# An attention layer and a mixture of experts on eight cores: where four kinds of step stand in the order of work

## The chip, the cores and the metric

The kernel runs on all 8 cores of one Trainium2 chip, the same program on each, and nothing is exchanged between the cores. The metric is the device time of the slowest core in microseconds. Engines are called as in the profile: PE (TensorE, matmuls; PEld are its weight loads), ACT (ScalarE), DVE (VectorE), POOL (GpSimd) and SP (SyncE). POOL and SP also issue the DMAs.

## The reference

The input x has the shape 4 x 4096 x 1024. One layer is computed, with layer norms after each half:

```
Q, gate = x @ Wq + bq        (1024 columns and one gate per head); K, V likewise
Q, K    = rmsnorm over the 64 channels of each of 16 heads
out     = softmax(Q K^T / 8) V * sigmoid(gate) ; out @ Wo + bo
x1      = layernorm(x + out)
shared  = (silu(x1 @ ws_gate) * (x1 @ ws_up)) @ ws_down
scores  = sigmoid(x1 @ gate_w^T); the two best of 16 experts, weights normalised, times 2.5
routed  = sum over both of weight * (silu(x1 @ w_gate[e]) * (x1 @ w_up[e])) @ w_down[e]
y       = layernorm(x1 + routed + shared)
```

Each core computes 2048 query rows of one batch entry and for them the keys and values of all 4096 rows.

## The kernel before

**Lists of steps.** The order of work is written out at the top of the file as two lists, `ATT` and `FFN`. Every engine walks through both and executes its own part of each step, so the order of a list is the order on each engine. Engines wait for each other by semaphores and never overtake within an engine.

**First projections** (`prolog_steps`, line 58). The input comes transposed in 8 tiles `xT` of 512 rows. For the first pair of heads PE computes per tile the keys, for the first four tiles the queries (`kq`, L539, 8 matmuls of 512 columns into one bank), the gates of those tiles (`gate`, L594) and the values (`vp`, L577, 32 matmuls of 128 columns). DVE evacuates keys and queries with the bias (`kqe`, L666), squares them (L671), and PE sums the squares per head (`ss`, L552), which DVE adds into `stats`. When all are in, ACT computes 1/sqrt as Ln and Exp (`rstd`, L617 and L623), PE spreads it over the channels (`bc`, L562) and DVE multiplies keys and queries by it (L691). Then attention starts.

**Attention** (`attention_steps`, line 117). There are 8 head pairs, each with 4 query blocks of 512 and 32 key tiles of 128, which makes 1024 iterations n. Step `s` of an iteration is two matmuls side by side on the upper and lower half of PE's rows, one per head (L487, L490), then ACT takes the exponential of 128 x 1024 scores (L611). Step `pv` multiplies four iterations' worth of exponentials by the values (L513, L515), three iterations behind. In the gaps of every second iteration stand the projections of the next pair (`pair_pieces`, line 95), evenly spread. At the end of a query block come `oev`, `epi1`, `inv` and `epi2`: the block is copied, its denominators are inverted, and it is gated and written to `OgT` (L740, L745, L747). POOL loads the weights of the pair after next (`wload`) and copies the experts' weights to `w16` in HBM as bf16.

**Output projection and first norm** (`ln1_pieces`, line 177). For each of 16 tiles of 128 rows: `wo` (L841, two halves of 8 matmuls), `p1` adds it to x, `st` takes the statistics, `sr` is 1/sqrt on ACT, `xb` writes normalised rows `x2b` (L898), which SP stores to `xrow`, `xt` transposes them (L852), `xe` copies them to `x2T` (L903), `sc` and `se` give the router's logits. In the last pair, a query block's four tiles are placed in the gaps after that block's `epi2`. What is left of three blocks is drained after the last iteration, the fourth block's tiles go into `ffn_steps`.

**Banks.** `psP` has two banks of PSUM for everything beside scores and outputs: long uses alternate, a short use inside a long one takes the other bank. Who uses which is fixed by `psp_uses` (line 235) from the lists.

**Shared and routed units** (`ffn_steps`, line 207). 8 shared units of 256 rows, then 32 routed ones: 16 that hold two gathered tiles of 128 rows, 16 that hold one. These stand so that every second of them is, with this data, mostly empty (its indices are out of bounds and nothing is moved). Unit k has `gu` (L1196: gate half, then up half, 64 matmuls; Silu on ACT L1245, product on DVE L1268) and `dn` (L1221, one matmul group per half tile into `psOa` or `psOb`); `dn` of k-1 follows `gu` of k. DVE adds the shared results (L1289), ACT evacuates routed ones (L1253). `xg` (L1207) transposes gathered rows. The routing, parts `r0` to `r9`, `rm` and `rt`, is a long chain of small DVE operations, placed by `ROUTE_AT` at units 3 to 7.

**POOL's order in the routed units** (`ffn_pool`, line 1336): per unit it issues the gather of the next unit's weights (3.1 MB, L1307, four slots), the scatter of finished rows (L1331) and the gather of the next unit's rows (L1322, four buffers):

```python
            for b in range(NB + 3):
                if b + 1 < NB:
                    fetch_weights(p, b + 1, last)
                if b >= 3:
                    send_rows(p, b - 3, last)
                if b + 1 < NB:
                    fetch_rows(p, b + 1, last)
```

**End** (`final_dve`, `final_act`). For each of 16 tiles DVE adds the two gathered expert outputs with their weights (L1353, L1356), ACT squares with a row sum (L1378), DVE makes mean and variance in four operations of one column (L1364 to L1370), ACT takes Ln and Exp of it and normalises (L1386, L1388), SP stores.

## Time and profile before

| | us |
|---|---|
| median of 3 runs (lowest, highest) | 1890.49 (1853.88, 2097.6) |
| the profiled execution | 1846.35 |
| its span, slowest core (core 3); the others | 1844.8; 1826.2 to 1842.6 |
| busy PE / ACT / DVE / POOL | 1599.9 / 1259.9 / 715.6 / 284.6 |
| chain that ended last, share of the span | PE 70%, DMA 10%, DVE 8%, issue 6%, ACT 4% |
| of it, gathered rows `xg` on their way | 9% |

The page gives busy times over the span. PE and ACT are near full in about 100 to 1090 us (the page's slices 3 to 24); behind it the slices differ, and PE's granted clock (1.00 is 2.4 GHz) drops in several of them. So stages have to be read one by one. Busy time of matmuls is modelled: a group of matmuls ends a little after its last one has passed.

### The profile page before, as it was taken

What the parts mean: (1) busy time and instruction counts of PE and PEld (TensorE: products, weight loads), DVE (VectorE), ACT (ScalarE), POOL (GpSimd) and SP (SyncE); (2) the same over time, 40 slices, a digit from 0 to 9 for tenths busy, and PEclk for the clock granted to TensorE, in tenths of its full rate; (3) what the DMA queues carried; (4) which work ended last, traced back from release to release, by engine and by line L of the source; (5) the groups of instructions that cost most, each with busy time, mean ns of one, the idle gap of its engine ahead of it and who ended that gap; (6) DMA issues with size and microseconds to landing.
All of it is one profiled execution on the core that took longest, in us unless ns stands there. A gap on an engine that the chain in (4) does not pass through costs nothing.

```text
span 1844.8 us, 37825 instructions; the slowest of 8 cores (1826.2 to 1844.8 us)
## 1 busy us (share of the span) xinstructions
PE 1599.9 (87%) x13220; PEld 788.8 (43%) x13220; DVE 715.6 (39%) x1198; ACT 1259.9 (68%) x1319; POOL 284.6 (15%) x239
## 2 busy tenths in 40 slices
PE   4799999999999999999999987995886998887740
PEld 2333433433433433433443442332564666666530
DVE  3434334334334444444444332445546221211137
ACT  0089999999999999999999998880110122222238
POOL 2010010010010010010000017314311334333310
PEclk9999999999999999999999999997998999989875
DMA  9699089079069069159200049000002999965446
GB/s 155 93 100 101 2 95 104 4 89 105 10 82 110 13 75 107 22 65 109 29 2 1 2 96 213 24 13 32 21 7 88 331 323 327 320 202 208 171 156 250
DMA packets 74356, 196.28 MB, mean 106 GB/s; under 512 B 9390, under 2 KB 44590, under 8 KB 70084
## 3 DMA queue, kind: packets, MB, share of 16 engines
q0 software_dynamic: 61760, 163.19, 47.7%
q1 hardware_dynamic: 12420, 30.68, 4.8%
q8 instruction: 119, 1.95, 0.4%
q14 instruction: 57, 0.47, 0.1%
HBM read 273.09 MB, written 75.50 MB: 189 GB/s over the span
## 4 chain that ended last, share of the span: by engine, by line
PE 70%; DMA 10%; DVE 8%; issue 6%; ACT 4%; POOL 1%; DVEq 0%; SPq 0%; ACTq 0%; POOLq 0%
PE psS L487 13%; PE psOb L513 11%; PE psOa L513 11%; PE psP L539 9%; DMA xg<-xrow,gix 9%; PE psP L577 7%; PE psS L1196 5%; PE psP L841 3%; PE psOa L1221 2%; PE psOb L1221 2%; ACT Pring L611 2%; PE psP L562 1%; DVE Ob_sb L713 1%; PE psP L552 1%; DMA bvb<-bv_bc 1%
## 5 line engine op out<-in xcount | busy, mean ns | idle before, releaser
L611 ACT ACTIVATE Pring<-psS,ecol 128x1024 bf16<-128x1024 f32 x1024 | 1092.1, 1116 | 54.8 <-PE psS L490 50.8
L487 PE MATMUL psS<-Q_sb,K_sb 64*128 64x512 bf16 x1024 | 391.3, 383 | 11.4 <-ACT Pring L611 11.2
L490 PE MATMUL psS<-Q_sb,K_sb 64*128 64x512 bf16 x1024 | 391.8, 383 | 0.0
L513 PE MATMUL psOa<-Pring,Vp 64*128 64x512 bf16 x1024 | 263.7, 378 | 12.6 <-DVE Ob_sb L713 11.2
L515 PE MATMUL psOb<-Pring,Vp 64*128 64x512 bf16 x1024 | 264.2, 378 | 0.0
L515 PE MATMUL psOa<-Pring,Vp 64*128 64x512 bf16 x1024 | 262.1, 376 | 0.0
L513 PE MATMUL psOb<-Pring,Vp 64*128 64x512 bf16 x1024 | 262.0, 376 | 0.0
L539 PE MATMUL psP<-xT,W_p 128*128 128x512 bf16 x768 | 227.4, 387 | 6.6 <-DVE Gq_sb L740 3.5
L487 PEld LDWEIGHTS psS<-Q_sb,K_sb 64*128 64x128 bf16 x1024 | 95.4, 93 | 233.0 <-issue 161.7
L1196 PE MATMUL psS<-xgT,WS 128*128 128x256 bf16 (+1 forms) x2048 | 174.9, 246 | 0.0
L1196 PEld LDWEIGHTS psS<-xgT,WS 128*128 128x128 bf16 x2048 | 159.5, 98 | 19.3 <-issue 1.1
L577 PE MATMUL psP<-W_p,xT 128*128 128x128 bf16 x2048 | 153.8, 220 | 7.0 <-DVE Gq_sb L740 4.0
L577 PEld LDWEIGHTS psP<-W_p,xT 128*128 128x128 bf16 x2048 | 119.7, 98 | 81.8 <-issue 74.1
L1268 DVE TENSOR_TENSOR hbuf<-psS,sil 128x1024 bf16<-128x1024 f32 (+1 forms) x40 | 40.5, 1012 | 271.2 <-PE psS L1196 271.2
L1253 ACT ACTIVATE eo<-psOa 128x512 bf16<-128x512 f32 x48 | 28.7, 597 | 168.9 <-PE psOa L1221 168.9
L513 PEld LDWEIGHTS psOa<-Pring,Vp 64*128 64x128 bf16 x1024 | 96.6, 94 | 102.5 <-issue 23.3
L1245 ACT ACTIVATE sil<-psS 128x1024 bf16<-128x1024 f32 (+1 forms) x40 | 34.1, 853 | 147.5 <-PE psS L1196 147.4
L513 PEld LDWEIGHTS psOb<-Pring,Vp 64*128 64x128 bf16 x1024 | 96.5, 94 | 89.0 <-issue 0.8
L684 DVE SCALAR_TENSOR_TENSOR stats<-psP,stats 24x512 f32<-24x512 f32 x88 | 59.6, 677 | 183.7 <-PE psP L552 183.6
L539 PEld LDWEIGHTS psP<-xT,W_p 128*128 128x128 bf16 x768 | 60.7, 98 | 153.3 <-issue 116.8
L779 POOL DMA_DIRECT2D W_p<-wqkv x6 | 3.4, 562 | 757.0 <-PE psP L577 672.4
L515 PEld LDWEIGHTS psOb<-Pring,Vp 64*128 64x128 bf16 x1024 | 96.6, 94 | 0.0
(198 smaller groups left out, 1837.8 us busy)
## 6 DMA issues: line engine op xcount, KB each, us to landing
w<-w_gate POOLq DMA_DIRECT2D x16, 1024.0 KB, 52.4
w<-w_up POOLq DMA_DIRECT2D x16, 1024.0 KB, 51.5
w<-w_down POOLq DMA_DIRECT2D x16, 1024.0 KB, 51.5
xT<-xTc POOLq DMA_DIRECT2D x8, 1024.0 KB, 38.3
xacc<-xkv SPq DMA_DIRECT2D x16, 512.0 KB, 27.0
y<-xacc SPq DMA_DIRECT2D x16, 512.0 KB, 2.7
W_p<-wqkv POOLq DMA_DIRECT2D x8, 768.0 KB, 7.4
xrow<-x2b SPq DMA_DIRECT2D x16, 256.0 KB, 2.0
```

The lines of the kernel that those rows point to most:

```text
L487: t.matmul(psS[:, buf * 1024:buf * 1024 + 512], K_sb[wb][0:64, kof:kof + 128], Q_sb[wb][0:64, qof:qof + 512], start=True, stop=True, tile_ ...
L490: t.matmul(psS[:, buf * 1024 + 512:buf * 1024 + 1024], K_sb[wb][64:128, kof:kof + 128], Q_sb[wb][64:128, qof:qof + 512], start=True, stop= ...
L513: t.matmul(low[:], Vp[wb][0:64, lv:lv + 128], Pring[0:64, lp:lp + 512], start=begin, stop=end, tile_position=(0, 0))
L515: t.matmul(high[:], Vp[wb][64:128, hv:hv + 128], Pring[64:128, hp:hp + 512], start=begin, stop=end, tile_position=(64, 0)).then_inc(pv_don ...
L539: mm = t.matmul(X, W_p[:, woff + d * 128:woff + (d + 1) * 128], xT[:, tcx * 4096 + d * 512:tcx * 4096 + (d + 1) * 512], start=(d == 0), st ...
L577: mm = t.matmul(X[:, q * 128:(q + 1) * 128], xT[:, tb * 4096 + d * 512 + q * 128: tb * 4096 + d * 512 + (q + 1) * 128], W_p[:, woff + d * ...
L611: s.activation(Pring[:, slot * 1024:(slot + 1) * 1024], psS[:, buf * 1024:(buf + 1) * 1024], AF.Exp, bias=ecol[:], scale=0.125).then_inc(e ...
L684: v.scalar_tensor_tensor(stats[:], X[0:24, :], 1.0 / HD, stats[:], ALU.mult, ALU.add).then_inc(psp_free[b], 1)
L841: mm = t.matmul(X, OgT[:, d * NQ + g * 128:d * NQ + (g + 1) * 128], Wo_s[:, d * D + hh * 512:d * D + (hh + 1) * 512], start=(d == 0), stop ...
L1196: mm = t.matmul(psS[:, part * 1024 + mc * n:part * 1024 + (mc + 1) * n], W[:, at:at + 128], rows, start=(d == 0), stop=(d == DC - 1))
L1221: mm = t.matmul(psE[hh][:], hbuf[k % 2][:, mc * n + tl * 128:mc * n + (tl + 1) * 128], W[:, at:at + 512], start=(mc == 0), stop=(mc == 3))
L1268: v.tensor_tensor(hbuf[k % 2][:, 0:4 * n], psS[:, 1024:1024 + 4 * n], sil[k % 2][:, 0:4 * n], ALU.mult).then_inc(h_done, 1)
```

## The change

It has five parts. (1) The first projections become `prolog_piece(tc, part)`, four parts per input tile. After tile 0 and the keys of tile 1 the attention of the first pair begins, and one part stands before each of the first 27 iterations; `rstd` is computed per tile (8 times), `bc` follows one tile later, the four gates go together at tile 4. The second pair's projections start at iteration 27 and are spread over the 51 gaps left. The first weights are loaded in three pieces, and `ne24` and `eg_b` (for `bc` and `epi2`) ahead of input tiles 1 to 7. (2) `ln1_pieces` is one list for all 16 tiles, with `sr` and `xb` of a tile earlier in it; a tile's `wo` is held back until its block is ready. (3) What is left of it, and the last block's `epi1`, `inv`, `epi2`, is merged into `ffn_steps`, with a credit of 1.7 (1.3 from unit 2 on) per group of 8 `gu` matmuls or per `dn` group. Routing parts move to behind `dn`, up to one unit earlier. (4) Rows are gathered two units ahead and before the weights, with 8 buffers. (5) The last statistics, Ln and Exp are taken for two tiles at once. The computation itself is the same. `epilogue_pe` and `epilogue_dve` hold the old code of `epi1`, `inv` and `epi2`. In the diff, unchanged bodies and renamings are left out.

```diff
+def prolog_piece(tc, part):
+
+    keys = [("kq", 0, tc, d) for d in range(DC)]
+    queries = [("kq", 0, 8 + tc, d) for d in range(DC)] if tc < NQC else []
+    values = [("vp", 0, tc, h) for h in range(8)]
+    if part == 0:
+        out = keys + [("kqe", 0, tc)]
+        if tc >= 1:
+            out += [("bc", 0, tc - 1)]
+        if 1 <= tc <= NQC:
+            out += [("bc", 0, 7 + tc)]
+    elif part == 1:
+        out = queries
+        if queries:
+            out.insert(5, ("ss", 0, tc))
+            out.append(("kqe", 0, 8 + tc))
+        if tc == NQC:
+            out = [("gate", 0, i) for i in range(NQC)]
+    elif part == 2:
+        out = values[:4]
+        out.insert(3, ("ss", 0, 8 + tc if queries else tc))
+        out.append(("rstd", 0, tc))
+    else:
+        out = values[4:] + [("vpe", 0, tc)]
+    return out
...
+FIRST = 4 * NXC - 5
...
-def attention_steps():
-
+def attention_steps(rest):
+
+    for part in range(4):
+        yield from prolog_piece(0, part)
+    yield from prolog_piece(1, 0)
     yield ("s", 0)
-    pieces, chunks, mapping, sent, ended, outproj = [], 0, 0, 0, [], []
+    pieces, chunks, mapping, sent, ended, ready = [], 0, 0, 0, [], 0
+    outproj = list(ln1_pieces())
     for n in range(NIT + LAG):
+        if n < FIRST:
+            yield from prolog_piece((n + 1) // 4 + 1, (n + 1) % 4)
+        if n == FIRST:
+            yield ("bc", 0, NXC - 1)
+            yield ("wload", 2)
         if n + 1 < NIT:
             yield ("s", n + 1)
-        if n % 128 == 0 and n // 128 + 1 < NP:
-            pieces, chunks = list(pair_pieces(n // 128 + 1)), 4 * CHUNKS
+        if n == FIRST or n and n % 128 == 0 and n // 128 + 1 < NP:
+            pieces, chunks = list(pair_pieces(n // 128 + 1)), (128 - n % 128 + 1) // 2
         m, t = n - LAG, n % 32
...
+                    ready += 4
             yield from now
             cost = 0.0
-            while outproj and cost + outproj[0][0] < 0.9:
+            while cost + outproj[0][0] < 0.9 and (outproj[0][1][0] != "wo" or outproj[0][1][1] < ready):
...
-    yield ("epi1", NIT // 32 - 1)
-    yield ("inv", NIT // 32 - 1)
-    yield ("epi2", NIT // 32 - 1)
-    for _, step in outproj:
-        yield step
-
-
+    rest += outproj
...
+def ln1_pieces():
+
+    for i in range(NT + 3):
+        if i < NT:
+            yield 0.43, ("wo", i, 0, 0)
+            yield 0.43, ("wo", i, 0, 1)
+        if 0 <= i - 1 < NT:
+            yield 1.0 if i == NT else 0.0, ("sr", i - 1)
+        if 0 <= i - 3:
+            yield 1.5 if i == NT + 2 else 0.45, ("sc", i - 3)
+            yield 0.0, ("se", i - 3)
+        if i < NT:
+            yield 0.43, ("wo", i, 0, 2)
+            yield 0.43, ("wo", i, 0, 3)
+            yield 0.0, ("p1", i, 0)
+        if 0 <= i - 1 < NT:
+            yield 0.0, ("xb", i - 1)
+        if i < NT:
+            yield 0.43, ("wo", i, 1, 0)
+            yield 0.43, ("wo", i, 1, 1)
+        if 0 <= i - 2 < NT:
+            yield 2.0 if i == NT + 1 else 0.5, ("xt", i - 2)
+            yield 0.0, ("xe", i - 2)
+        if i < NT:
+            yield 0.43, ("wo", i, 1, 2)
+            yield 0.43, ("wo", i, 1, 3)
+            yield 0.0, ("p1", i, 1)
             yield 0.0, ("st", i)
...
+def up_steps(k):
+    for part in range(2):
+        for mc in range(4):
+            yield ("gu", k, part, mc)
+        yield ("h" if part else "silu", k)
+def down_steps(k):
+    for i in range((FIRST_Q[k + 1] - FIRST_Q[k])):
+        yield ("dn", k, i)
+def gathered_steps(k):
+    if NSH <= k < NU:
+        for h in range(len(UNITS[k - NSH][1])):
+            yield ("xg", k - NSH, h)
+MERGED = 2
+AFTER_DOWN = {1: (("r0",), ("r1",)), 2: (("rm",), ("r2",), ("r3",)), 3: (("r4",), ("r5",), ("r6",)),
+              4: (("r7",), ("r9",))}
+def ffn_steps(rest):
+    blk = NIT // 32 - 1
+    yield ("epi1", blk)
+    yield ("inv", blk)
+    credit, epi = 0.0, 4
+    for k in range(MERGED):
+        steps = list(up_steps(k)) + (list(down_steps(k - 1)) if k else [])
+        for step in steps:
+            yield step
+            if step[0] not in ("gu", "dn"):
+                continue
+            epi -= 1
+            if epi == 0:
+                yield ("epi2", blk)
+            credit += 1.7
+            while rest and rest[0][0] <= credit and (
+                    epi <= 0 or rest[0][1][0] != "wo" or rest[0][1][1] < NT - 4):
+                cost, piece = rest.pop(0)
+                credit -= cost
+                yield piece
+    for k in range(MERGED, NU):
+        for step in up_steps(k):
+            yield step
+            if rest and step[0] == "gu":
+                credit += 1.3
+                while rest and rest[0][0] <= credit:
+                    cost, piece = rest.pop(0)
+                    credit -= cost
+                    yield piece
+            if step == ("gu", NSH - 2, 1, 0):
+                yield ("rt",)
+                yield ("r8",)
+        if k >= NSH:
+            yield from gathered_steps(k + 1)
+        yield from down_steps(k - 1)
+        yield from AFTER_DOWN.get(k - 1, ())
+        if k == NSH - 1:
+            yield from gathered_steps(k + 1)
+        assert k > MERGED or not rest
+    yield from down_steps(NU - 1)
...
-        xg = [T(f"xg{i}", (128, D), BF16, B0 + i * 2 * KB) for i in range(4)]
+        xg = [T(f"xg{i}", (128, D), BF16, (B0, C0 + 32 * KB)[i // 4] + i * 2 * KB) for i in range(8)]
...
-            g.dma_start(out=W_p[:, 0:3 * D], in_=wqkv[0]).then_inc(w_in[0], 16)
+            g.dma_start(out=W_p[:, D:2 * D], in_=wqkv[0][:, D:2 * D]).then_inc(w0_in[1], 16)
             g.dma_start(out=xT[:, 0:DC * 512], in_=xTc[0]).then_inc(x_in[0], 16)
+            g.dma_start(out=W_p[:, 0:D], in_=wqkv[0][:, 0:D]).then_inc(w0_in[0], 16)
+            g.dma_start(out=W_p[:, 2 * D:3 * D], in_=wqkv[0][:, 2 * D:3 * D]).then_inc(w0_in[2], 16)
             g.dma_start(out=sel[:], in_=sel_d).then_inc(set0_in, 16)
             g.dma_start(out=Wg_s[:], in_=wg_r).then_inc(set0_in, 16)
+            g.dma_start(out=ne24[:], in_=ne24_d).then_inc(set1_in, 16)
+            g.dma_start(out=eg_b[:], in_=eg_d).then_inc(set1_in, 16)
             for tc in range(1, NXC):
                 g.dma_start(out=xT[:, tc * DC * 512:(tc + 1) * DC * 512],
                             in_=xTc[tc]).then_inc(x_in[tc], 16)
-            g.dma_start(out=ne24[:], in_=ne24_d).then_inc(set1_in, 16)
-            g.dma_start(out=eg_b[:], in_=eg_d).then_inc(set1_in, 16)
...
-                    psp_end(g, ("bc", 0, 11) if c == 2 else ("vp", c - 2, 7))
+                    psp_end(g, ("vp", c - 2, 7))
...
-                    psp_evacuated(s, SS_AT[12 * c + 11])
+                    r = LAST_RSTD[step][1]
+                    psp_evacuated(s, LAST_SS[step][0])
                     s.activation(lnst[:], stats[:], AF.Ln).then_inc(rstd_ln, 1)
-                    s.wait_ge(rstd_ln, c + 1)
-                    if c == 0:
+                    s.wait_ge(rstd_ln, r + 1)
+                    if r == 0:
                         s.wait_ge(consts_set, 3)
                     else:
-                        after_norm(s, c - 1, 11)
+                        psp_evacuated(s, LAST_BC[step][0])
...
-                if q >= 4:
-                    psp_end(p, ("xg",) + TILES[q - 4][0:2])
-                p.indirect_dma_start(out=xg[q % 4][:], out_offset=None, in_=xrow,
+                if q >= 8:
+                    psp_end(p, ("xg",) + TILES[q - 8][0:2])
...
+            fetch_rows(p, 1, last)
             for b in range(NB + 3):
+                if b + 2 < NB:
+                    fetch_rows(p, b + 2, last)
                 if b + 1 < NB:
                     fetch_weights(p, b + 1, last)
                 if b >= 3:
                     send_rows(p, b - 3, last)
-                if b + 1 < NB:
-                    fetch_rows(p, b + 1, last)
...
-                if i >= 1:
-                    g = i - 1
-
-                    v.wait_ge(sq2_op, g + 1)
-                    v.wait_ge(sum_op, 2 * g + 2)
-                    v.tensor_scalar(mvc(g, 2), mvc(g, 0), -1.0 / D, None, ALU.mult).then_inc(st2_op, 1)
-                    v.tensor_scalar(mvc(g, 3), mvc(g, 1), 1.0 / D, EPS_LN, ALU.mult,
+                if i >= 2 and i % 2 == 0:
+                    k = i // 2 - 1
+                    v.wait_ge(sq2_op, i)
+                    v.wait_ge(sum_op, 2 * i)
+                    v.tensor_scalar(fin_stat(k, 2), fin_stat(k, 0), -1.0 / D, None,
+                                    ALU.mult).then_inc(st2_op, 1)
+                    v.tensor_scalar(fin_stat(k, 3), fin_stat(k, 1), 1.0 / D, EPS_LN, ALU.mult,
                                     ALU.add).then_inc(st2_op, 1)
...
-            for i in range(NT + 1):
+            for i in range(NT + 2):
                 if i < NT:
                     s.wait_ge(sum_op, 2 * i + 2)
                     if i >= 1:
                         s.wait_ge(sq2_op, i)
                     s.activation(sqj[:], xacc[i][:], AF.Square, accum_out=mvc(i, 1)).then_inc(sq2_op, 1)
-                if i >= 1:
-                    g = i - 1
-                    s.wait_ge(st2_op, 4 * g + 4)
-                    s.activation(mvc(g, 5), mvc(g, 3), AF.Ln).then_inc(rs2_op, 1)
-                    s.wait_ge(rs2_op, 3 * g + 1)
-                    s.activation(mvc(g, 6), mvc(g, 5), AF.Exp, scale=-0.5).then_inc(rs2_op, 1)
-                    s.wait_ge(rs2_op, 3 * g + 2)
+                if i >= 2:
+                    g, k = i - 2, (i - 2) // 2
+                    if g % 2 == 0:
+                        s.wait_ge(st2_op, 4 * k + 4)
+                        s.activation(fin_stat(k, 5), fin_stat(k, 3), AF.Ln).then_inc(rs2_op, 1)
+                        s.wait_ge(rs2_op, 4 * k + 1)
+                        s.activation(fin_stat(k, 6), fin_stat(k, 5), AF.Exp, scale=-0.5).then_inc(rs2_op, 1)
+                    s.wait_ge(rs2_op, 4 * k + 2 + g % 2)
```

## Rows read from the trace of the kernel before

**Rows 1.** Table by stretches: length, busy time (instructions), granted clock, DMA share, GB/s.
```profile
21.70:95.10 73.40, 56.45 (x409) 28.60 (x409) 37.39 (x59) 6.53 (x8) 0.00 (x0) 0.92 0.72 114
95.10:236.80 141.70, 139.11 (x1134) 56.27 (x1133) 52.90 (x84) 137.95 (x131) 7.29 (x9) 0.98 0.61 66
...
1242.90:1429.90 187.00, 137.01 (x985) 88.36 (x982) 103.96 (x205) 21.24 (x34) 43.28 (x16) 0.88 0.10 36
1429.90:1645.90 216.00, 199.29 (x1634) 145.22 (x1633) 44.53 (x55) 55.13 (x81) 79.83 (x79) 0.98 0.94 309
1645.90:1777.50 131.60, 99.77 (x1187) 76.54 (x1184) 19.40 (x29) 27.79 (x47) 43.65 (x43) 0.88 0.45 167
...
1500.00:1615.60 115.60, 103.07 (x823) 73.48 (x821) 23.14 (x27) 29.62 (x44) 41.79 (x42) 0.99 1.00 323
```

**Rows 2.** Timeline before the first scores: start us, us, engine, line, operation.
```profile
82.39 1.28 ACT L617 ACT_TABLE_LOAD   x1 [22.03 <-DVE stats L684]
...
94.62 0.58 PE L562 MATMUL psP<-rrow,ne_s 128*128 128x512 bf16 x1
95.14 0.60 PE L487 MATMUL psS<-Q_sb,K_sb 64*128 64x512 bf16 x1
```

**Rows 3.** PE in the prologue: a group by line (busy, mean ns, idle), one in time.
```profile
L562 PE MATMUL psP<-rrow,ne_s 128*128 128x512 bf16 x12 | 6.9, 589 | 7.2 <-ACT rrow L623 4.2 <-DVE K_sb L691 2.2 <-DVE Q_sb L691 0.7
...
43.24 3.61 PE L539 MATMUL psP<-xT,W_p 128*128 128x512 bf16 x16 [0.94 <-DVE Vp L697]
```

**Rows 4.** Timeline of DVE, one key tile and its rescale.
```profile
35.57 0.75 DVE L666 TENSOR_SCALAR K_sb<-psP,bk_cs 128x512 bf16<-128x512 f32 x1 [1.34 <-PE psP L539]
36.43 0.43 DVE L671 TENSOR_TENSOR ksq<-K_sb 128x512 bf16<-128x512 bf16 x1
...
86.03 0.69 DVE L691 TENSOR_TENSOR Q_sb<-Q_sb,psP 128x512 bf16<-128x512 bf16 x1 [3.72 <-PE psP L562]
```

**Rows 5.** Waits of PE, 1087 to 1242.9: us in total, times, longest.
```profile
PE psP L852 <- DVE x2b L898: 3.1, 2, 2.0
```

**Rows 6.** PE by line, 1242.9 to 1429.9.
```profile
L1196 PE MATMUL psS<-x2T,WS 128*128 128x256 bf16 x512 | 61.5, 284 | 0.0
L841 PE MATMUL psP<-Wo_s,OgT 128*128 128x512 bf16 x128 | 34.0, 418 | 0.7 <-DVE x2T L903 0.4 <-issue 0.2
```

**Rows 7.** Waits of PE, 1243 to 1293 (first row) and 1293 to 1430.
```profile
PE psP L852 <- DVE x2b L898: 20.7, 6, 7.4
...
PE psOa L1221 <- DVE xacc L1289: 18.5, 7, 8.2
PE psP L852 <- DVE x2b L898: 6.5, 2, 3.7
```

**Rows 8.** Waits of PE, 1430 to 1645 (first row) and 1645 to 1778.
```profile
PE psP L1207 <- DMA xg<-xrow,gix: 16.2, 18, 3.5
...
PE psP L1207 <- DMA xg<-xrow,gix: 31.4, 7, 6.6
```

**Rows 9.** Timeline of POOL: issues of weights, two-tile units, then one-tile units.
```profile
1471.49 0.99 POOL L1307 DMA_INDIRECT WS<-w,wix  x1 [5.29 <-ACT eo L1253]
...
1483.01 0.99 POOL L1307 DMA_INDIRECT WS<-w,wix  x1 [5.37 <-ACT eo L1253]
...
1679.47 1.00 POOL L1307 DMA_INDIRECT WS<-w,wix  x1 [8.97 <-ACT eo L1253]
...
1696.61 1.01 POOL L1307 DMA_INDIRECT WS<-w,wix  x1 [7.79 <-ACT eo L1253]
```

**Rows 10.** Timeline of DVE at the end, one tile.
```profile
1830.27 1.28 DVE L1353 SCALAR_TENSOR_TENSOR xacc<-ga,r,xacc 128x1024 f32<-128x1024 bf16 x1
...
1832.87 0.15 DVE L1364 TENSOR_SCALAR mv<-mv 128x1 f32<-128x1 f32 x1
...
1833.55 1.28 DVE L1353 SCALAR_TENSOR_TENSOR xacc<-ga,r,xacc 128x1024 f32<-128x1024 bf16 x1
```

336 lines of the change are left out of this document (147 added, 189 removed).

## The prediction

> **What bounds the kernel now.** I read the busy times by stage first, then the waits of TensorE (PE), then single stretches. In the table by stage [rows 1] each row is a length, then the engines' busy time, then the granted clock and the DMA share. The reader is to see five different limits. In 21.7 to 95.1 us ScalarE (ACT) works 6.5 us: the projections of the first head pair run alone. In 95.1 to 236.8 PE and ACT are both busy for 138 us or more of 141.7: nothing is to be had there but by giving it less work. In 1242.9 to 1429.9 PE is busy 137 of 187 us at a clock of 0.88. In the units of two tiles (to 1645.9) the DMA queues are full: in 1500 to 1615.6 share 1.00 at 323 GB/s. In the units of one tile (to 1777.5) neither is: PE 99.8 of 131.6, DMA 0.45. At the end DVE and ACT work alone [rows 10].
>
> **Part 1: exponentials start among the first projections.** The serial piece that leaves the path is short and visible: from ACT's table load at 82.39 to the first scores at 95.14 [rows 2], 12.8 us in which PE has twelve small matmuls, at 589 ns each because its clock had dropped, and waits 7.2 us [rows 3]. Projections and attention then share PE, so the new bound is PE's sum, not ACT's. PE's work in the prologue is 56.45 busy [rows 1], less 12 x (0.589 - 0.38) = 2.5 at full clock, less some 2 because a busy group ends 0.17 after its last start (16 matmuls 3.61, or 0.216 from start to start [rows 3]): 52. The 141.7 us of the first pair's 128 iterations stay, in sum: the second pair's projections are squeezed from 64 into 51 gaps, but 101 iterations have them where 128 had, so PE does the same. New waits: (a) ahead of the first scores about 5, since square sums, Ln with its 1.28 table load, Exp and the first rescale follow each other with two pieces of projection to cover them; (b) every fourth iteration the scores need the key tile just projected. VectorE (DVE) takes it in order: evacuation (0.86 to the next op), square 0.43, rescale 0.69 [rows 4], with 0.2 of hand-over 2.2 us after the last key matmul, of which PE fills 0.4 with two rescale matmuls: 1.8, seven times, 12.6. Behind the waiting scores stand the value matmuls of the block, so PE can't fill it. Sum: 21.7 + 52 + 141.7 + 5 + 12.6 = 233.0 against 236.8: **-4**. Seven more pairs of Ln and Exp, of 24 rows each, take ACT at most 14 us; the 27 exponentials of this stretch leave it more than that free, because PE is late. If PE were not, they would be paid. The four gates go together into one iteration (7 us of PE, already in the 52). POOL's constants (416 KB) move ahead of the input tiles; they delay them by under 3 us, and the waits view of this stretch names no input tile as what PE waited for. Wait (b) is shown nowhere before: at least 0, as a rescale could be early, at most 3.5 each (another DVE op of 0.7 and a bank behind it), so the part lies between -17 and +9. I take 1.8, as its three DVE times are all shown.
>
> Scores run on half the rows of PE and projections on all. The first scores start at 95.14, before the full-height matmul of 94.62 to 95.20 has ended [rows 2], and the 141.7 us hold such changes at every gap already, so I add nothing for the 27 new places. The Trainium skill (TensorEngine Tiling (Array Packing), Key Properties) says that changing the tiling mode drains the engine; by that each of 54 changes would wait for the matmul in flight, about the 0.17 that its end lags, and the part would be 9 us dearer. The trace's start ahead of that end speaks against it.
>
> **Part 2: last pair (1087 to 1242.9).** The schedule still places about 8 of 16 output tiles here. What changes is the order: normalised rows are set half a tile before their transpose, and the 3.1 us that PE waits for them [rows 5] should go: **-3** (bounds -3 and +3, the same wait moved). The single long wait, for the first gated block, stays as it is.
>
> **Part 3: norms merged with shared units (1242.9 to 1429.9).** PE's work at full clock: 512 gate/up matmuls of 256 columns at 0.108, 55; 128 of the output projection, 28; 112 down matmuls, 24 (0.216 each); transposes, scores, routing 10: 117 [rows 6]. Today 20.7 + 6.5 = 27.2 us of waits stand before the transposes and 18.5 before down matmuls [rows 7]; the rest of the 187 is the slow clock after them. Between the last tiles' pieces now stand gate/up groups of 8 matmuls (0.9 us), and a tile's rows are set more than half a tile ahead. I leave 10 of the 27. Of the 18.5, caused by routing ops in front of DVE's additions, I leave 8, since the routing steps now follow the additions instead of splitting them. Group starts 4, short waits of down matmuls 3, clock 2: 117 + 27 = 144, so **-43**. Cover: DVE works 104 us in this stage [rows 1], 72% of 144; were it in the way, the waits return. Bounds: 130 (half those waits) and 165 (all 45.7 kept, full clock).
>
> **Part 4: rows two units ahead.** PE waits for gathered rows 16.2 us in the two-tile units and 31.4 in the one-tile ones [rows 8]. There a pair (one with weights, one empty) takes 17.1 us, 1679.47 to 1696.61; a two-tile unit, which does the same work as two of them, took 11.5 where nothing held it, 1471.49 to 1483.01 [rows 9]. The rows now stand before the 3.1 MB of weights in POOL's queue, so their time behind it goes. Late next are those weights: issued when the unit four back has finished, 11.5 of work ahead of use, and needing 3.1 MB at 323 GB/s = 9.7 plus about 2.5 to issue and land: 1 us per pair. So 8 x (11.5 + 1) = 100 for 131.6: -32. In the two-tile units 11.5 is PE's pace, but 4.2 MB at 323 GB/s need 13.0: order doesn't change bytes. Only the start gains: the second unit's rows and weights are asked for before the seventh shared unit is over instead of beside it, and the table of places comes half a unit earlier: -10. Together **-42**; bounds -18 (rival C) and -55 (no wait at all in either).
>
> **Part 5: last statistics in pairs.** DVE's cycle is 3.28 per tile (1830.27 to 1833.55), of which 0.68 are four ops on one column [rows 10]; half of it saved 16 times is 5.4. ACT begins its first normalisation one tile later (3.0), partly behind its table load: **-3**, bounds 0 and -5.
>
> **Sum.** The profiled execution took 1846.35 us, span 1844.8. 1846.35 - 4 - 3 - 43 - 42 - 3 = 1751. The three runs shown lie at 1853.88, 1890.49 and 2097.6, the profiled one below all; the lowest stands 1.0041 above it. I give the time on that scale: **1759**. About 2% (37 us) is what can be told from no change here.
>
> **Rivals.** Times on the same scale.
> A, forecast, chance 0.48.
> B, wait (b) hardly exists because the rescale is done while PE still queues: part 1 gives -17, 1746. For it: DVE is idle half of the prologue [rows 1]. Against: its order is fixed in the code. 0.12.
> C, transfers become the wait in the one-tile units. A pair needs 3.67 MB; in 11.5 us that is 319 GB/s, as much as was ever moved [rows 1], and what is left over from the full queues before comes on top. A pair then takes 14.5: part 4 is -18, 1783. For it: 13.0 per unit right before; against: share 0.45 now. 0.17. The Trainium skill (HBM Reference, Specifications) gives some 358 GB/s per core with both cores of a pair at work: a pair then would need 10.3 us and C would fall away; the trace shows 323.
> D, DVE, in order, holds PE in the merged stage: it ends at 165, 1779. For it: during the 17 us of two gate/up units with eight tiles' norms DVE has nearly as much to do as PE. 0.15.
> F, C and D and +9 in part 1: 1817. 0.04.
> E, **slower**: the two banks of psP hand over in order, four uses per output tile, 31 uses in the merged stage. If each short piece meets a DVE that is at gate/up work, it waits as long as the long single waits before transposes do now (eight of them, the longest 3.7 and 7.4 in the two halves of the stage [rows 7]). At 3.7 the stage is 117 + 115 + 17 = 249, in all 1864 against 1853.88. It beats the gains from (187 + 52 - 134) / 31 = 3.4 us each. 0.04, as it takes the worst wait for the mean.
> That nothing moves (first scores still near 95) is excluded by the order of steps.
>
> **Numbers.** Likeliest 1759. B to C covers 1746 to 1783; with the bounds of each part the range is 1722 to 1814, leaving out E, F and all low ends together. Faster by over 2%: A to D, 0.92; within 2%: F and half of E, 0.06; slower by over 2%: the other half, 0.02.
>
> **What would show it.** First exponential near 36 us; pair one over near 233, PE waits of about 1.8 before every fourth scores (B: none). First routed gate/up matmul 142 to 146 us after the last value matmul; waits before transposes under 12. No wait for xg in the one-tile units, a pair at 12 (C: 14 and over, DMA share 0.8 or more). DVE 3.0 per tile at the end. Wrong would be a first-pair end past 242, a merged stage over 165, or weights waits over 2 us a unit.

## The result and the profile after

The changed kernel takes 1784.9 us in the median of four runs (1767.44 to 1850.36), the kernel before beside it 1883.7. The ratio is 0.947 with a 95% interval of 0.931 to 0.963, so it is faster. I had said 1759 with a range of 1722 to 1814. The lowest run stands 8 us above my number, the median 26. A program on all cores runs in one of two states from execution to execution; the ratio is taken from the faster one, and the profiled execution (1797.25 us) was in the slower, in which one die lags.

Rows of the cores view of the changed kernel: span and mean granted clock, with the medians of the two dies.

```profile
core 1: 1795.7 us, clock 0.967
...
core 4: 1749.3 us, clock 0.973
...
die 0 (median of its cores): 1774.5 us, clock 0.973
die 1 (median of its cores): 1747.1 us, clock 0.974
```

Die 0 is 27 us slower at nearly the same clock, and its core 1 sets the time. I compare the stages on die 1 (cores 4 to 7); whichever die has the shorter spans in a run is called its faster die from here on. The other comes back below. From the page of core 1, busy times and the chain that ended last:

```profile
PE 1592.9 (89%) x13220; PEld 787.2 (44%) x13220; DVE 709.4 (40%) x1166; ACT 1267.3 (71%) x1318; POOL 286.9 (16%) x241
...
PE 79%; DVE 7%; issue 6%; ACT 3%; DMA 3%; DVEq 0%; POOL 0%; ACTq 0%; SPq 0%; another core or an unknown queue 0%; POOLq 0%
```

PE's share of the chain rose from 70% to 79%, that of DMA fell from 10% to 3%: the waits for gathered rows are gone. Busy time hardly moved, the span became shorter around it.

Table by stretches on core 4, columns as in [rows 1]:

```profile
37.00:116.00 79.00, 66.71 (x498) 32.48 (x496) 27.54 (x45) 42.03 (x48) 1.22 (x2) 0.94 0.46 73
116.00:191.80 75.80, 74.31 (x528) 27.05 (x530) 34.40 (x56) 69.69 (x65) 6.07 (x8) 1.00 1.00 109
...
1241.98:1385.20 143.22, 123.09 (x970) 82.48 (x969) 100.89 (x200) 21.12 (x34) 47.63 (x21) 0.98 0.19 66
1385.20:1585.40 200.20, 192.03 (x1635) 144.22 (x1635) 41.98 (x53) 54.52 (x81) 75.26 (x75) 1.00 0.99 334
1585.40:1684.70 99.30, 90.45 (x1185) 73.79 (x1182) 18.73 (x29) 27.35 (x46) 41.13 (x41) 0.97 0.63 222
1684.70:1749.00 64.30, 0.00 (x0) 0.00 (x0) 44.14 (x80) 45.16 (x82) 1.50 (x2) 0.54 0.75 262
```

In the merged stage the granted clock is 0.98 where it was 0.88 [rows 1]; the DMA share is 0.99 for 0.94 in the two-tile units and 0.63 for 0.45 in the one-tile ones.

For comparison I cut every execution at the same events: the 129th exponential (first of pair two), the 897th (first of the last pair), the last exponential, the first routed gate/up matmul, that of the 17th routed unit (the first one-tile unit), the last down matmul, the end. Before: mean of cores 4 to 7. After: the same cores. Again: the changed kernel in a later execution, mean of all eight cores.

| us | before | after | again | change, predicted |
|---|---|---|---|---|
| to the 129th exponential | 236.9 | 234.6 | 233.8 | -2.3, -4 |
| seven pairs to the 897th | 850.6 | 851.5 | 851.1 | +0.9, 0 |
| last pair, to the last exponential | 155.2 | 150.0 | 149.8 | -5.2, -3 |
| to the first routed gate/up | 189.4 | 146.8 | 147.6 | -42.6, -43 |
| two-tile units | 206.0 | 193.4 | 193.4 | -12.6, -10 |
| one-tile units | 131.1 | 106.0 | 108.8 | -25.1, -32 |
| last down matmul to the end | 67.6 | 64.3 | 64.4 | -3.3, -3 |
| span | 1836.8 | 1746.7 | 1749.0 | -90.1, -95 |

The expectations below give the first row of the changed kernel 1 us too low and its last pair 1 us too high, as they were written with the 128th and the 896th exponential in their place (233.6 for 234.6, 151.1 for 150.0; 221.8 for 222.8 after early rescales). The table and the text count them alike in every run.

The sum agrees within 5 us on the faster die. The experiments ask whether each row came about as I said. In several it didn't.

### The profile page after: what moved, and what is told of

Its sections match the earlier page's. It is cut to its first block, busy times and chain, and to the rows that moved or that the text cites. A ratio compares the mean times of both kernels' runs of the same rounds, so it can differ in the third digit from the quotient of the medians.

```text
span 1795.7 us, 37922 instructions; the slowest of 8 cores (1743.0 to 1795.7 us)
## 1 busy us (share of the span) xinstructions
PE 1592.9 (89%) x13220; PEld 787.2 (44%) x13220; DVE 709.4 (40%) x1166; ACT 1267.3 (71%) x1318; POOL 286.9 (16%) x241
## 4 chain that ended last, share of the span: by engine, by line
PE 79%; DVE 7%; issue 6%; ACT 3%; DMA 3%; DVEq 0%; POOL 0%; ACTq 0%; SPq 0%; another core or an unknown queue 0%; POOLq 0%
PE psS L603 14%; PE psOa L629 12%; PE psOb L629 12%; PE psS L1278 11%; PE psP L648 10%; PE psP L688 7%; PE psOa L1304 3%; PE psOb L1304 3%; PE psP L923 3%; ACT Pring L722 2%; PE psP L1290 2%; DMA xT<-xTc 1%; PE psP L661 1%; PE psP L671 1%; DVE Ob_sb L825 1%
## 5 line engine op out<-in xcount | busy, mean ns | idle before, releaser
L1328 ACT ACTIVATE sil<-psS 128x1024 bf16<-128x1024 f32 (+1 forms) x40 | 34.1, 853 | 184.6 <-PE psS L1278 104.1
L688 PE MATMUL psP<-W_p,xT 128*128 128x128 bf16 x2048 | 157.9, 221 | 4.7 <-DVE Gq_sb L576 4.2
L629 PEld LDWEIGHTS psOa<-Pring,Vp 64*128 64x128 bf16 x1024 | 96.4, 94 | 100.8 <-issue 21.9
L629 PEld LDWEIGHTS psOb<-Pring,Vp 64*128 64x128 bf16 x1024 | 96.7, 94 | 88.9 <-issue 1.4
L631 PEld LDWEIGHTS psOa<-Pring,Vp 64*128 64x128 bf16 x1024 | 96.7, 94 | 0.0
```

The lines of the kernel that those rows point to most:

```text
L629: t.matmul(low[:], Vp[wb][0:64, lv:lv + 128], Pring[0:64, lp:lp + 512], start=begin, stop=end, tile_position=(0, 0))
L631: t.matmul(high[:], Vp[wb][64:128, hv:hv + 128], Pring[64:128, hp:hp + 512], start=begin, stop=end, tile_position=(64, 0)).then_inc(pv_don ...
L688: mm = t.matmul(X[:, q * 128:(q + 1) * 128], xT[:, tb * 4096 + d * 512 + q * 128: tb * 4096 + d * 512 + (q + 1) * 128], W_p[:, woff + d * ...
```

## Experiments

Each run starts from the changed kernel and changes what its heading says; where an edit changes two things, the text says so. Stages are those of the table, means of the cores named. Each was profiled in one execution, so a difference of 1 or 2 us in a row says little: the last pair, whose steps most of them leave alone, took 148.4 to 152.2 us in the means of eight cores.

**The changed kernel again.** No edit.

> The changed kernel once more, beside the next ones on one chip. In its first profile one die ran the one-tile units in 106.0 us (mean of four cores), the other in 118.7, at the same granted clock (0.973): there PE shows waits of the kind issue, 11 to 15 us of them on each core, at runs of a few short matmuls. Theory (a property of the changed kernel on the chip, not one bad execution): again one die with issue waits and one-tile units of 112 us or more, the other at 100 to 110 with waits for weights of 4 to 10 us. Rival (one bad execution): both dies at 102 to 110.

Lowest run 1761.6, median 1788.7 of four. One-tile units: 112.2 us on cores 0 to 3, 105.4 on cores 4 to 7. Issue waits in them: 0.5 to 12.0 us on cores 0 to 3 (5.1 to 16.8 in the first profile), none on cores 4 to 7. The waits of PE in the one-tile units, first on core 1, then on core 5 (us in total, times, longest):

```profile
PE psP L1290 <- issue: 6.9, 9, 1.4
PE psOa L1304 <- issue: 3.6, 7, 0.8
```

```profile
PE psS L1278 <- DMA WS<-w,wix: 7.0, 4, 3.6
```

The theory held: two different limits on the two dies. "Issue" is time in which PE waited for nothing that the profile shows.

**The old start.** The first pair's steps come from the list of the kernel before, the transfers at the start stay those of the change:

```
-    for part in range(4):
-        yield from prolog_piece(0, part)
-    yield from prolog_piece(1, 0)
+    yield from prolog_steps()
     yield ("s", 0)
...
-        if n < FIRST:
-            yield from prolog_piece((n + 1) // 4 + 1, (n + 1) % 4)
```

> Part 1 undone: the first pair is projected and rescaled as a whole before the first scores, as in the kernel before; all else as in the changed kernel. In the changed kernel the 129th exponential (first of the second pair) starts at 232.5 to 235.7 us on the four cores of the undisturbed die, in the kernel before at 236.2 to 237.7. My theory (projections and attention share PE, so that only about 4 us are gained): 129th exponential back at 236 to 238, every later stage as long as in the changed kernel, so 3 to 4 us longer in all. Rival (the early start gains more, and the gain is lost again behind it, in the pairs or the last pair): with the old start the pairs to the last exponential become shorter than the 1002.6 us of the changed kernel by 2 us or more, and the total differs by under 1.5.

First exponential at 92.8 us, 129th at 233.9 (mean of eight cores), against 235.2 and 233.8 in the two executions of the changed kernel; the stages behind it 850.8 and 150.2, as there. Neither theory: starting attention 57 us earlier gained nothing that stands out of the cores' spread of 3 us. Where the 3 us against the kernel before came from is in the first operations of DVE and the first projections, core 4 of the kernel before, then of this one:

```profile
19.91 0.21 DVE L638 TENSOR_REDUCE tiny<-qn_row 1x1 f32<-1x64 f32 x1 [19.91 <-DMA bvb<-bv_bc]
...
21.51 6.34 PE L539 MATMUL psP<-xT,W_p 128*128 128x512 bf16 x16
```

```profile
16.43 0.21 DVE L771 TENSOR_REDUCE tiny<-qn_row 1x1 f32<-1x64 f32 x1 [16.43 <-DMA bvb<-bv_bc]
...
18.03 5.08 PE L670 MATMUL psP<-xT,W_p 128*128 128x512 bf16 x16
```

PE starts 3.5 us earlier, with the new transfers (the first pair's weights in three parts, the keys' first) and without the new order. What it waits for isn't the weights themselves: its first matmul takes constants of DVE, and DVE waits for six small transfers of SP, of which the bias `bvb` is the last to be asked for. They are in 3.5 us sooner. That this is because fewer of POOL's bytes compete with them is likely and not shown. Ratio to the kernel before 0.952 (0.947 to 0.957).

**Early rescales.** The rescale of tile t-1 moves inside the eight projections of key tile t:

```
         out = keys + [("kqe", 0, tc)]
-        if tc >= 1:
-            out += [("bc", 0, tc - 1)]
-        if 1 <= tc <= NQC:
-            out += [("bc", 0, 7 + tc)]
+        if 1 <= tc <= NQC:
+            out.insert(6, ("bc", 0, 7 + tc))
+        if tc >= 1:
+            out.insert(3, ("bc", 0, tc - 1))
```

> The rescales of tile t-1 are put inside the eight projections of key tile t instead of behind its evacuation, so that DVE has rescaled before the scores ask for it. Theory (wait b is on the path): in the changed kernel PE waits 7.8 us in 6 places for the rescaled key tile and its clock falls to 0.66 to 0.9 after some of them; without them the 129th exponential comes 8 to 12 us earlier, at 222 to 226 instead of 232.5 to 235.7, and the total falls by as much. Rival 1 (the wait moves): PE then waits for the row of factors from ACT or for a psP bank, the S waits fall but other waits rise by as much, 129th exponential at 231 to 235. Rival 2 (ACT is the limit): exponentials are then back to back in the stretch, which they are not now.

129th exponential at 222.8 (eight cores, 221.7 to 224.4), 11 to 12 us earlier. Waits of PE in the stretch on core 4, of the changed kernel (21.7 to 116 us), then of this one (36 to 112):

```profile
PE psS L603 <- DVE K_sb L803: 7.8, 6, 2.0
PE psP L671 <- DVE K_sb L777: 3.9, 4, 1.0
PE psP L648 <- DMA xT<-xTc: 2.0, 1, 2.0
```

```profile
PE psP L671 <- DVE K_sb L803: 1.5, 3, 0.5
...
PE psS L603 <- DVE K_sb L803: 0.9, 1, 0.9
```

and its stretches, to be read against 37 to 116 above, whose clock is 0.94:

```profile
36.00:104.00 68.00, 62.37 (x502) 29.93 (x500) 29.06 (x47) 43.06 (x48) 2.22 (x3) 1.00 0.54 87
104.00:222.00 118.00, 115.68 (x962) 49.10 (x962) 50.96 (x81) 108.66 (x102) 5.08 (x7) 1.00 0.69 79
```

Wait (b) is on the path, and it costs its own length and the clock after it: of the waits for `K_sb` 9.3 us go (11.7 to 2.4), and with them 0.06 of 79, some 5 us of slower clock. In the whole kernel the gain is smaller: mean span 1741.5 against 1749.0 with the old start on the same chip, and the slowest cores can't be told apart (ratio 0.950, 0.946 to 0.953), since they lose their time in the one-tile units (113.4 on cores 4 to 7).

**Blocks.** The pieces of the last tiles stand in three blocks behind gate/up 0, 1 and 2 again, and the last block's `epi2` ahead of them all:

```
+    yield ("epi2", blk)
...
+    for k in range(3):
+        yield from up_steps(k)
+        if k:
+            yield from down_steps(k - 1)
+        yield from part[k + 1]
```

> Only the merging of part 3 undone: the output projection, norms and transposes of the last tiles stand as three blocks behind gate/up of shared units 0, 1 and 2, as in the kernel before; the routing steps stay where the changed kernel has them. Last exponential to first routed gate/up is 146.8 us in the changed kernel (mean of four cores), 189.4 in the kernel before. Theory (the 27 us of waits before transposes plus the clock they cost are what the merging removed, and the 18.5 before down matmuls belong to the routing steps): 27 + some 15 us of slow clock + 4 come back, stage 175 to 185. Rival (the waits before down matmuls, from the routing order, were what mattered): stage under 160.

156.7 us on cores 0 to 3, the faster die of this run, against 146.8 on that of the changed kernel; over all eight cores 159.2 against 147.6 of the second execution. By its number this is the rival, but the rival's cause is only a part, as the next two runs show. Merging alone is worth 10 to 12 us, not 42.

**Blocks in the old order.** As the last one, and within a tile the old order: `sr` half a tile later, `xb` behind the next tile's `st`, and the transposes half a tile earlier, so that a row is set just before it is transposed:

```
+        for hh in range(2):
...
+            if hh == 0 and 0 <= i - 2 < NT:
+                yield 0.5, ("xt", i - 2)
...
+            if hh == 1 and 0 <= i - 3:
+                yield 0.45, ("sc", i - 3)
...
+            if hh == 1 and 0 <= i - 1 < NT:
+                yield 0.0, ("sr", i - 1)
...
         if i < NT:
...
+            yield 0.0, ("st", i)
         if 0 <= i - 1 < NT:
             yield 0.0, ("xb", i - 1)
```

> The merging undone (blocks behind gate/up of the first three shared units) and the inner order of the norms undone too: the statistics' Ln and Exp half a tile later, the normalised row only behind the next tile's statistics; routing steps as in the changed kernel. Theory (the waits before the transposes, 27.0 us before and under 1 with blocks alone, come from that inner order): they come back as 20 us or more, with the clock they cost the stage is 180 to 192 against 159.2 with blocks alone; and the last pair (897th to last exponential) goes back from 151 to 153 or 155. Rival (they came from the routing or from DVE's load): stage under 165, waits before transposes under 5.

176.6 us over all eight cores, 17.4 more than blocks alone; 174.7 on the faster die (here cores 4 to 7), 18.0 more. Waits of PE in the stage, core 4, with blocks alone and then with the old order too:

```profile
PE psOa L1294 <- DVE xacc L1363: 11.0, 7, 3.1
PE psP L932 <- DVE Gq_sb L566: 5.2, 1, 5.2
```

```profile
PE psP L920 <- DVE x2b L966: 17.8, 6, 3.7
PE psOa L1290 <- DVE xacc L1359: 10.3, 7, 3.5
PE psP L920 <- DVE Gq_sb L562: 5.5, 1, 5.5
```

The wait of the transposes for the normalised rows (`x2b`) is absent with blocks and comes back with the old order: 17.8 us, about as much as the stage grew. It belongs to the order within a tile, not to the merging. What blocks alone bring back is one wait for the gated block, 5.2, and a lower clock (0.95 for 0.98 on core 4). The last pair took 151.0 for 150.0, which is within the spread named above.

**Old places of the routing.**

```
+ROUTE_AT = {3: (("r0",), ("r1",)), 4: (("rm",), ("r2",), ("r3",)), 5: (("r4",), ("r5",), ("r6",)),
+            6: (("r7",), ("rt",), ("r8",)), 7: (("r9",),)}
...
-        if k >= NSH:
-            yield from gathered_steps(k + 1)
+        yield from ROUTE_AT.get(k, ())[:1]
+        yield from gathered_steps(k + 1)
         yield from down_steps(k - 1)
-        yield from AFTER_DOWN.get(k - 1, ())
...
+        yield from ROUTE_AT.get(k, ())[1:]
```

> Only the places of the routing steps undone: one unit later than in the changed kernel, the first of each group ahead of the down matmuls instead of behind them, and the gathered rows' transposes ahead of them too; the merging stays. Last exponential to first routed gate/up is 146.8 us in the changed kernel, 159.2 with the merging undone, 189.4 in the kernel before. Theory (the places of the routing steps carry most of what the blocks did not, through the waits of down matmuls on DVE, 18.4 before and 8.3 after): 165 to 178 us. Rival (the inner order of the norms, rows set half a tile ahead of their transposes, carries it): 147 to 155 us. The first two-tile unit should also lose the start that the earlier table of places gave: first routed gate/up to the 17th unit's 200 to 205 us instead of 193.4, by the theory; unchanged by a rival that puts that gain on the rows' place in the queue.

On cores 4 to 7, the faster die here, 156.9 us for 146.8; over all eight 160.3 for 147.6. Two-tile units 203.1 (all eight cores) for 193.4. The waits of PE in the stage, core 4:

```profile
PE psOa L1301 <- DVE xacc L1370: 17.9, 6, 8.5
```

The down matmuls wait 17.9 us for DVE again, as in [rows 7], for 10.0 in the changed kernel. Stage between theory and rival, two-tile units as in the theory: about 10 of their 12.6 us are the earlier table of places. The three steps, each on the faster die of its run, add up to 9.9 + 18.0 + 10.1 = 38.0 of the 42.6 us; no run undoes all three at once.

**Rows one unit ahead, behind the weights.**

```
-            fetch_rows(p, 1, last)
             for b in range(NB + 3):
-                if b + 2 < NB:
-                    fetch_rows(p, b + 2, last)
                 if b + 1 < NB:
                     fetch_weights(p, b + 1, last)
+                if b + 1 < NB:
+                    fetch_rows(p, b + 1, last)
```

> Rows fetched one unit ahead and behind the weights, as in the kernel before, with the eight row buffers kept. In the changed kernel the two-tile units take 193.4 us (first routed gate/up to that of the 17th unit) and the one-tile units 106.0 (from there to the last down matmul); before 206.0 and 131.1. Theory (place in the queue decides, not the number of buffers): two-tile units 201 to 207, one-tile units 126 to 132. Rival (four buffers held the fetches back: the fetch of tile q waited for the transposes of tile q-4): two-tile 193 to 197, one-tile 106 to 114.

One-tile units 127.3 us, two-tile units 196.1 (all eight cores; 131.6 and 206.1 in the kernel before): by its number the theory, and the eight buffers alone do little. But this edit undoes two things, the distance and the place behind the weights; the next run takes them apart. Of the two-tile units' gain only 2.7 us are the rows'. Ratio to the kernel before 0.961 (0.958 to 0.964).

**Rows two units ahead, behind the weights.** The two fetches in the loop change places.

> Rows fetched two units ahead, but behind the weights of the next unit instead of ahead of them. With rows one ahead and behind, the one-tile units took 127.3 us; in the changed kernel 106.0. Theory 1 (distance alone is enough, since a unit's time of 5.8 us twice covers what the weights hold the queue): 104 to 110, and the waits for weights in them smaller than the 8.8 us of the changed kernel, as 0.5 MB less stands ahead of each load. Theory 2 (place ahead of the 3.1 MB decides): waits for xg return in every pair, 115 to 127. Two-tile units: 193 to 196 by both.

On cores 4 to 7 108.9 us and two-tile units 198.0, against 106.0 and 193.4. Theory 1 for the one-tile units: the distance is what counts, and with two units of it the rows need not stand ahead of the weights. Weights are still waited for, core 5 (7.0 us there in the changed kernel's second execution):

```profile
PE psS L1278 <- DMA WS<-w,wix: 8.0, 4, 2.3
```

so the rows ahead of them in the queue are not what makes them late. The 4.6 us in the two-tile units I can't explain.

**Weights in two transfers.** Gate/up and down of a routed unit apart, in the one-tile units gate/up asked for behind the gate/up matmuls of the unit four back:

```
+            elif b >= SPLIT and part == 0:
+                p.wait_ge(u_mm, NSH + b - 3)
             else:
                 p.wait_ge(dn_mm, FIRST_Q[NSH + b - 3])
...
+            lo, hi = ((0, 2 * DC * M), (2 * DC * M, 3 * DC * M))[part]
```

> Each load of routed weights is two transfers, gate/up (2.1 MB) and down (1.05 MB), with a semaphore each; in the one-tile units gate/up is asked for as soon as the unit four back has finished its gate/up matmuls, about 5 us before its down matmuls are done. The one-tile units wait 8.8 us for weights in the changed kernel, in 4 places, and run two groups at half clock behind. Theory (a load asked for 11.5 us ahead lands in 13.2; a third less to wait for and 4 us earlier covers it): weights waits under 2 us, one-tile units 94 to 99 instead of 106.0. Rival 1 (the queue's bytes are the limit there, a backlog from the full two-tile units): the waits stay, 103 to 107. Rival 2 (twice the packets and one more issue of 1.0 us on POOL each unit slow the full queue of the two-tile units): 193.4 becomes 197 or more.

On cores 4 to 7 the one-tile units take 95.9 us, no wait for weights is left, and PE is busy all the time (core 5):

```profile
1576.00:1670.00 94.00, 93.94 (x1264) 76.08 (x1260) 20.01 (x31) 30.45 (x51) 57.73 (x58) 1.00 0.59 204
```

The two-tile units take 196.8 us on that die, 3.4 more than in the changed kernel, near what rival 2 named. On cores 0 to 3 the one-tile units take 129.4, cores 1 and 3 need 209 and 208 in the two-tile units, and the whole is slower than the changed kernel: ratio 0.978 (0.975 to 0.981) to the kernel before. The theory holds on one die. On the other no wait for weights is left either (core 1 has issue waits of 19.3 us in 31 places), so the weights aren't its limit.

**No weights in the one-tile units.**

```
+            if b >= NBIG:
+                p.indirect_dma_start(out=WS[r][0:2, :], out_offset=None, in_=w16,
...
+                return
```

> Leaves out the weights of the one-tile units: of each load only 2 of 128 partitions are moved (49 KB for 3.1 MB), so these units compute with old weights. Asks what the issue waits of PE in these units come from. Theory (PE's own instructions come late while the transfers of weights fill the same memory or engines): issue waits on PE in the one-tile units fall under 2 us on every core, no waits for weights, and these units take 90 to 96 us on both dies. Rival (the instructions come too slowly by themselves, as the units have some 150 short PE instructions in 5.8 us): issue waits of 8 us or more stay on one die, whose one-tile units take 105 us or more, the other 92 to 96.

These units compute with whatever the slots held. Cores 4 to 7: 95.6 us each (95.5 to 95.8). Cores 2 and 3: 117.5 and 119.0; cores 0 and 1: 137. The stretch on core 5, the one on core 0, and the waits of PE on core 0, then on core 2:

```profile
1575.00:1672.00 97.00, 96.94 (x1287) 78.94 (x1285) 21.16 (x32) 31.52 (x52) 45.08 (x46) 1.00 0.09 25
```

```profile
1600.00:1737.00 137.00, 113.93 (x1273) 84.16 (x1288) 20.24 (x32) 30.99 (x53) 43.91 (x44) 0.89 0.05 15
```

```profile
PE psP L1290 <- issue: 16.9, 25, 1.4
```

```profile
PE psP L1290 <- issue: 3.9, 6, 1.1
PE psS L1278 <- issue: 2.5, 4, 0.8
```

DMA moves 15 GB/s and PE still stands still 16.9 us in 25 places of kind issue, so the transfers of weights are not what holds it up. The rival's numbers held; its cause, that the instructions come too slowly by themselves, is one reading of them and not shown. A part of core 0's 137 us is its lower clock (0.89 in this stretch); core 2 has 0.97 and waits all the same. The DMA view doesn't tell the dies apart in the queue of kind instruction: 10 packets in these units on each core, at 1.0 to 1.1 us each.

**Early rescales and late constants.** As above, and Wg, ne24 and eg behind input tile 1.

```
             for tc in range(1, NXC):
+                if tc == 2:
+                    g.dma_start(out=Wg_s[:], in_=wg_r).then_inc(set0_in, 16)
+                    g.dma_start(out=ne24[:], in_=ne24_d).then_inc(set1_in, 16)
+                    g.dma_start(out=eg_b[:], in_=eg_d).then_inc(set1_in, 16)
```

> The early rescales (129th exponential at 221.8 instead of 233.6) and, besides, the constants Wg, ne24 and eg behind input tile 1 instead of ahead of it, which should take away the wait of 1.8 to 2.0 us of the second key tile for its input. Theory: first exponential 33 to 34 us (35.2 with early rescales alone), 129th exponential at 219 to 221. Rival (the factors' constant ne24 then comes late and holds the first rescale): first exponential at 35 or later, 129th at 222 or later. In all 12 to 14 us less than the changed kernel on the same chip, by the theory.

First exponential at 39.2, 129th at 227.4: 4.6 us worse than early rescales alone. The waits of PE, core 4, 18 to 45 us:

```profile
PE psP L661 <- DMA Wg_s<-wg_r: 4.8, 1, 4.8
PE psP L671 <- ACT rrow L734: 1.9, 1, 1.9
```

The wait for the input tile is gone (2.5 us with early rescales alone), but the square sums wait for a semaphore that counts `sel` and `Wg` together, which I had overlooked. So the question of what ne24 ahead of the tile costs stays open. Ratio 0.948 (0.943 to 0.954): no version here beats the changed kernel by an amount that can be measured.

**Single statistics.** `final_dve` and `final_act` of the kernel before.

> Part 5 undone: statistics of the last normalisation tile by tile, all else as in the changed kernel. Last down matmul to the end: 67.5 us in the kernel before, 64.2 in the changed one. Theory (four ops on one column per pair instead of per tile): 67 to 68. Rival (the end gained from what came earlier, as the last rows are sent sooner): 64 to 65.

68.0 us from the last down matmul to the end, against 64.3: the theory.

## Why the prediction was right, and where it was not

**The time came 8 to 26 us too low, and the sum fitted better than what it was made of.** The working went through the stages of core 3, the slowest of the kernel before, and gave 1751, a span of some 1749 for the slowest core. The changed kernel has 1746.7 as the mean of the faster die and 1749.0 as the mean of all cores in the second execution, but its slowest core took 1765.3 there and 1795.7 in the first. So I met the mean, and the metric is the slowest core. Before, that core stood 8.7 us above the mean of the eight; after, 16.3 and 34.1. A large part of what it loses are issue waits, for which I had no term: on core 1 16.8 us in the one-tile units and 16.2 in the two-tile ones of the first execution, 12.0 in the one-tile units of the second. The failed step is this one: taking over the profiled core's distance from the others, with a scale of 1.0041 that only held one run of the kernel before against another. The trace of the kernel before had a warning: the one-tile units were read on core 3 alone [rows 8], and core 5 waits in this way among its waits for gathered rows:

```profile
PE psS L1196 <- issue: 2.2, 4, 1.0
PE psOa L1221 <- issue: 1.8, 5, 0.4
```

**Part 1, -4 for -2.3, and the number came of other causes.** I had missed two terms of opposite sign. The transfers at the start bring the first matmul 3.5 us forward; I had treated the new order of transfers only as a delay of the input tiles. (Even that was at the low end: the waits of the kernel before named no input tile, those of the changed one name one, 2.0 us.) The interleaving, which I had at -4, gave nothing that can be measured. Wait (b) was told rightly in kind (6 waits, the longest 2.0, 7.8 in all for 12.6), and taking it away, with the waits of the rescales beside it, gave 11 to 12. What I had not priced is the clock: 0.94 over 79 us, some 5 us, for waits that I counted at their own length. And I had set the changes between half and full height at nothing. The timeline of PE, core 4, in that stretch:

```profile
53.04 0.39 PE L688 MATMUL psP<-W_p,xT 128*128 128x128 bf16 x4
53.35 0.39 PE L603 MATMUL psS<-Q_sb,K_sb 64*128 64x512 bf16 x1
...
55.34 0.38 PE L629 MATMUL psOb<-Pring,Vp 64*128 64x512 bf16 x1
...
55.55 0.38 PE L629 MATMUL psOb<-Pring,Vp 64*128 64x512 bf16 x1
...
55.86 1.47 PE L648 MATMUL psP<-xT,W_p 128*128 128x512 bf16 x6
```

From a half-height matmul to the next of its kind 0.21 us pass, to a full-height one 0.31: a change costs 0.10. The Trainium skill (TensorEngine Tiling (Array Packing), Key Properties) says that the engine drains when the tiling mode changes; by that rule I had worked out 9 us, by the rows it is 0.10 for each change of this direction. The start of [rows 2] that lay ahead of the matmul's end was no proof against it: an end in the trace lags, so I should have compared starts. The way back costs about as much: the four narrow matmuls from 53.04 need some 0.22 us, and the next scores start 0.31 later. The first pair has 27 + 51 = 78 places with projections for 64, so the 14 more cost some 1.4 us in each direction.

**Part 2, -3 for -5.2.** The wait of 3.1 for `x2b` is gone from the last pair, as said (core 4 shows none there). But the run with the old order, in which rows are again set just before their transposes, doesn't bring it back (it has 1.9 for the gated block in its place) and is only 1 us longer here. So the cause of this row is open, and its size is uncertain by the spread of 148.4 to 152.2.

**Part 3, -43 for -42.6, a right sum with the causes mixed.** The stage was to be 144 and is 146.8 (143.2 from the last attention matmul to the first routed gate/up on core 4). Waits before transposes: 10 expected, 0.6 measured. Waits before down matmuls: 8 expected, 10.0 measured. I had put the 17 us of the first kind down to the merged gate/up groups as much as to the rows set ahead; the runs give 18.0 to the order within a tile, 9.9 to the merging and 10.1 to the routing. Rival D was absent: the waits on DVE's rows stay under 1 us at 100.9 us of DVE work. Rival E was absent too: bank hand-overs (L923 and L942 on DVE) total 7 us, none over 2.1, instead of 3.7 each:

```profile
PE psOa L1304 <- DVE xacc L1373: 10.0, 7, 3.4
PE psP L923 <- DVE logits_s L991: 3.5, 3, 1.9
PE psP L942 <- DVE x2T L985: 2.1, 1, 2.1
...
PE psP L934 <- DVE xacc L963: 0.6, 2, 0.4
```

**Part 4, -42 for -37.7.** The two-tile start was right in size and cause (-10; 203.1 back from 193.4 with the old routing). In the one-tile units no wait for rows is left, as said. But I took the gain off a wrong length. The 131.6 us start at 1645.9; the first gate/up of a one-tile unit on that core starts here:

```profile
1637.31 3.74 PE L1196 MATMUL psS<-xgT,WS 128*128 128x128 bf16 x64
```

From there to the last down matmul core 3 took 139.8 us. From 139.8 to my 100 it is -40, the whole 1751 on the scale of the runs instead of 1759, and so farther from every run. That the row of the table seems to fit is luck: cores 4 to 7 needed 131.1 in the kernel before.

The 100 itself was 92 (eight pairs of 11.5) and 8 of waits for weights. This term was right in size. The gate/up matmuls of core 4 with such a wait ahead of them, and the one in between:

```profile
1593.85 5.25 PE L1278 MATMUL psS<-xgT,WS 128*128 128x128 bf16 x64 [3.55 <-DMA WS<-w,wix]
...
1621.32 5.17 PE L1278 MATMUL psS<-xgT,WS 128*128 128x128 bf16 x64 [2.80 <-DMA WS<-w,wix]
...
1639.99 3.74 PE L1278 MATMUL psS<-xgT,WS 128*128 128x128 bf16 x64
1646.96 3.73 PE L1278 MATMUL psS<-xgT,WS 128*128 128x128 bf16 x64 [1.06 <-DMA WS<-w,wix]
...
1660.02 3.73 PE L1278 MATMUL psS<-xgT,WS 128*128 128x128 bf16 x64 [1.40 <-DMA WS<-w,wix]
```

The waits come to 8.8 us, in four units instead of one in every pair. Two terms were missing: the edges of the stage, 3.6 (it holds the last two-tile unit's down matmuls and its own end; without any weights it takes 95.6, not 92), and the clock, 2.9 (5.25 and 5.17 for 3.74). 92 + 3.6 + 8.8 + 2.9 = 107.3, for 108.0 on core 4. A load lands 13.2 us after its issue in the median (11.7 to 16.0), for the 12.2 I had.

Rival C isn't what happened, though 106.0 lies between my 100 and the 116 of its eight pairs of 14.5: it wanted a DMA share of 0.8 or more, the share is 0.63, and asking for gate/up weights earlier removed the waits at 0.59. The Trainium skill (HBM Reference, Specifications) has some 358 GB/s per core with both cores of a pair at work. By that, an estimate, a load would land after 3.1 MB / 358 + 2.5 = 11.2 us, just in time for its use 11.5 after. The trace had 331 in the full stretch and landings after 13.2, so the measurement decides against it here.

**Part 5, -3 for -3.3.** Right, by its own run (+3.7 when undone).

## What to carry to other kernels

Undo each part by itself even where the sum fits: here two errors of 3 to 4 us hid each other in one part, and in another the gain came from the order within a tile more than from the merging that it was named for. Cut a stage at an instruction, not at a round time: a start read 8.6 us late made one forecast look better than it was. When the waits that held a short-instruction stage are removed, look at PE's issue waits on every core, because the metric is the slowest one. An order written by hand deserves one question for each wait that is left: could what is waited for be issued one piece earlier; here such a move, a few lines long, gave 11 to 12 us at its place and 7.5 in the mean span of the cores.
